# Graph attention layer on one core: the adjacency is cast and transposed by DMA instead of on TensorE

## The chip, the cores and the metric

The kernel runs on one core of one Trainium2 chip. Its metric is the device time of one execution, in microseconds (us); less is better.

## The reference: what is computed

There are N = 2048 nodes with D = 256 features and a symmetric 0/1 adjacency `adj` (2048 x 2048, f32, 16.8 MB).

```python
h0 = jnp.maximum(_layernorm(x, axis=-1), 0.0)
type_sum = adj @ h0                                  # both adjacencies are the same one
attn_a = sigmoid(concat([type_sum, h0], 1) @ Wa.T + ba)
attn_b = sigmoid(concat([type_sum, h0], 1) @ Wb.T + bb)
h = h0 @ W_sa
scores = (h @ a_sa[0, :D])[:, None] + (h @ a_sa[0, D:])[None, :]
e = where(adj != 0, exp(-leaky_relu(scores, 0.01)), 0.0)
x_a = (e / (e.sum(axis=1, keepdims=True) + 1e-05)) @ h
x_b = adj @ (h0 @ W_gcnb) + b_gcnb
out = x + sigmoid(attn_a * x_a + attn_b * x_b)
```

## The kernel before, in words

Every engine runs its own list of instructions, in an order written out by hand; semaphores join them. There are two phases.

**The first phase** (to about 50 us) makes what the sums need. x comes in 16 blocks of 128 nodes and is normalised (ACT and POOL, `normalise`), transposed on TensorE (`transpose_tokens`, L829), and multiplied by W_sa and by W_gcnb with the gate columns (`products`, L849). Values are kept as a high and a low f32r part: `g_hi`/`g_lo` for the convolution, `h_hi`/`h_lo` for the attention. ACT takes the high parts out of PSUM (`products_hi`), DVE the low ones (`products_lo`). `spread_sl` (L873) and `take_sl` (L454) lay the left score of every node along the free axis of all partitions. POOL also makes a copy of it times 0.01 (L330), since the leaky score is built as the smaller of two terms.

**The second phase** sums. The output is cut into 8 blocks of 256 rows (RB = 2 groups of 128). For each block the kernel goes over 8 tiles of 256 columns (TB = 2 times 128), with `n = s * 8 + t`. TensorE needs each tile with its columns on the partitions. For each tile:

- SP loads the adjacency as f32, 512 KB for two tiles (`load`, L277).
- TensorE transposes four 128x128 squares of it as bf16 into PSUM (`transpose_tile`, L886), two tiles at a time and four tiles ahead of their use.
- ACT copies that to f32r in SBUF (`take_adj`, L470, tile `adjT`).
- DVE builds the argument (`argument`, L634, twice 128x256), and ACT takes its exponential (`exponential`, L460, twice 128x256).
- POOL fills `e` with zeros (`clear`, L339); DVE copies the exponential into it where the transposed adjacency in PSUM is not zero (`select`, L646).
- ACT rounds it to `e_hi` (`high_part`, L475), POOL subtracts to `e_lo` (L347).
- TensorE runs 20 matmuls of 256 or 258 columns (`sum_tile`, L909 to L917): for each row group four for the convolution, then six for the attention.

`adjT`, `e`, `e_hi`, `e_lo`, `score` and the transposed adjacency have four buffers each. The accumulators, two PSUM banks for the convolution and two for the attention, have one. So TensorE begins row group r of the next block only when DVE has taken the convolution sum (`take_sums`, L665, `conv_ready`) and ACT the attention sum (`take_sums`, L492, `att_sum_ready`). Both engines do that behind tile 2 of the next block (TAKE = 2): ACT runs `exponential(3)`, the sum of group 0, `high_part(2)`, the sum of group 1; DVE runs `select(2)`, then its sums. After them come the gates (`weigh`), the blend (`blend`, L697, L705), a tanh (`squash`, L504), POOL's last two steps (L354, L359) and the store.

Of the kernel before, what the change touches and what calls it, by code (L numbers as in the profile page):

```python
# [4 lines left out]
P = 128  # L29


def graph_layer(nc, x, adj, w_sa, a_sa, w_gcnb, b_gcnb, wa, ba, wb, bb, out):
    f32, f32r = mybir.dt.float32, mybir.dt.float32r
    bf16, u16 = mybir.dt.bfloat16, mybir.dt.uint16
# [4 lines left out]
    DC = D // P  # L39
# [10 lines left out]
    LOAD = 2  # L50
    LOADS = TILES // LOAD
# [3 lines left out]
    RIGHT99, RIGHT01, LEFT = 2, 3, 4  # L55
    OWN = 6
    CAT = SELF + OWN
    CLEAR_AHEAD = 2
    RING = 4
    ERING = 4  # L60
    STAGE_AHEAD = 4
    STAGE_AT_ONCE = 2
# [10 lines left out]
    assert TILES % RING == 0 and TAKE < RING == STAGE_AHEAD and STORE + 1 < TILES  # L73
    assert TILES % STAGE_AT_ONCE == 0 and N == BLOCKS * ROWS

    with ExitStack() as ctx:
# [3 lines left out]
        def sem(name):  # L80
# [5 lines left out]
        ident_b = sb("ident_b", [P], bf16)  # L86
# [21 lines left out]
        neg_v = sb("neg_v", [DC, 2])  # L108
        neg_sl = sb("neg_sl", [N])
        neg_sl01 = sb("neg_sl01", [N])  # L110
# [6 lines left out]
        adj_sb = sb("adj_sb", [LOADS, RB, LOAD * TW])  # L117
# [22 lines left out]
        staged = [bank[4 + i][:, :].bitcast(bf16)[:, 0:TB * ROWS].rearrange("p (b r) -> p b r", b=TB)  # L140
                  for i in range(RING)]

        adj_b = adj_sb[:, :, :, :].bitcast(bf16).rearrange("p q r (j two) -> p q r j two", two=2)[:, :, :, :, 1]


# [6 lines left out]
        adj_loaded = [sem(f"adj_loaded{q}") for q in range(LOADS)]  # L152
        ident_cleared = sem("ident_cleared")
        ident_ready = sem("ident_ready")
        ident_b_ready = sem("ident_b_ready")
# [22 lines left out]
        sl01_ready = sem("sl01_ready")  # L178

        arg_ready = sem("arg_ready")  # L180
        exp_ready = sem("exp_ready")
        e_zeroed = sem("e_zeroed")
        tile_transposed = sem("tile_transposed")
# [29 lines left out]
        def later(s):  # L213

            return not isinstance(s, int) or s > 0

        def apart(engine, value):


            value = value if isinstance(value, int) else engine.to_reg(value)  # L220
            engine.wait_ge(ident_ready, 1)
            return value
# [28 lines left out]
        def ended(s, t):  # L251

            return isinstance(s, int) and s >= BLOCKS

        x_rows = x.rearrange("(b p) d -> p b d", p=P)
        adj_rows = adj.rearrange("(s r p) j -> s p r j", p=P, r=RB)
# [5 lines left out]
        def _(sp):  # L262
# [20 lines left out]
            def load_block(s):  # L283
                for q in range(LOADS):

                    sp.wait_ge(tile_transposed, TILES * (s - 1) + LOAD * (q + 1))
                    load(s, q)

            for q in range(LOADS):
                load(0, q)  # L290
            load_block(1)
            with sp.Fori(2, BLOCKS) as s:
                load_block(s)
                store(s - 2)
# [7 lines left out]
        def _(pool):  # L302
# [8 lines left out]
            nc.gpsimd.memset(w_cat[:, :, CAT - 1:CAT], 0.0)  # L311
            nc.gpsimd.memset(own_bias[:, 2:OWN], 0.0).then_inc(consts_ready, 1)
            pool.wait_ge(ident_ready, 1)
            nc.gpsimd.tensor_copy(ident_b[:, :], ident[:, :]).then_inc(ident_b_ready, 1)

# [10 lines left out]
            def scale_sl(g):  # L326

                pool.wait_ge(sl_taken, g + 1)
                tokens = slice(g * GW, (g + 1) * GW)
                nc.gpsimd.tensor_scalar(neg_sl01[:, tokens], neg_sl[:, tokens], SLOPE, 0.0,  # L330
                                        ALU.mult, ALU.add).then_inc(sl01_ready, 1)

            def clear(s, t):

                n = s * TILES + t
                used = apart(pool, n - ERING + 1)
                if later(s) or t >= ERING:
                    pool.wait_ge(e_lo_ready, used)
                nc.gpsimd.memset(e[:, t % ERING], 0.0).then_inc(e_zeroed, 1)  # L339

            def step(s, t):
                following = ahead_of(s, t, CLEAR_AHEAD)
                if not ended(*following):
                    clear(*following)

                pool.wait_ge(e_hi_ready, s * TILES + t + 1)
                nc.gpsimd.tensor_tensor(e_lo[:, t % RING], e[:, t % ERING], e_hi[:, t % RING].bitcast(f32),  # L347
                                        ALU.subtract).then_inc(e_lo_ready, 1)

            def finish(s):  # L350

                count = apart(pool, s + 1)
                pool.wait_ge(tanh_ready, count)
# [5 lines left out]
                nc.gpsimd.tensor_tensor(y[:, :, :], sig[:, :, :], x_sb[:, bass.ds(s * RB, RB), :],  # L359
# [21 lines left out]
            for t in range(CLEAR_AHEAD):  # L381
                clear(0, t)
            for g in range(2, GROUPS):
                for half in range(2):
                    normalise(g, half)
                scale_sl(g - 2)
            step(0, 0)
            scale_sl(GROUPS - 2)
            step(0, 1)
            scale_sl(GROUPS - 1)  # L390
            for t in range(2, STORE + 1):
                step(0, t)
# [14 lines left out]
        def _(act):  # L407
# [56 lines left out]
            def take_adj(s, t):  # L464
# [3 lines left out]
                if not isinstance(n, int) or n >= RING:  # L468
                    act.wait_ge(tile_summed, n - RING + 1)
# [520 lines left out]
```

## Time and profile before

| | us |
|---|---|
| median of 3 runs | 226.73 (225.35 to 227.27) |
| the profiled execution, its own time | 226.56 |
| its span, first to last instruction | 224.8 |
| TensorE busy in it | 211.4 |
| VectorE (DVE) busy | 183.4 |
| ScalarE (ACT) busy | 157.1 |
| GpSimd (POOL) busy | 144.3 |
| mean granted TensorE clock | 0.961 of full speed |

The busy time of an engine says how much it did, not whether it was waited for. The chain of waits says that: it goes back from the last instruction to what released it. A timeline row has the start, the length, engine, line, operation and names; the bracket tells how long the engine was idle ahead of it and what ended that. The length of one instruction overlaps the start of the next on the same engine, so what an instruction takes from its engine is the distance to the next start.

### The profile page before, as it was taken

How to read it: one execution, taken by the hardware profiler on the slowest of the kernel's cores; microseconds unless marked ns; L12 is line 12 of the kernel's file. 1: busy time of each engine (PE TensorE's matmuls, PEld its weight loads, DVE VectorE, ACT ScalarE, POOL GpSimd, SP SyncE). 2: the span in 40 equal slices, each digit the busy share in tenths (PEclk: the TensorE clock that was granted, in tenths of full speed). 3: DMA queues.
4: the chain of work that ended last, by engine and by line, in shares of the span. 5: the costliest groups of instructions: out<-in, count | busy, mean ns of one | idle time of the engine just before them, and what ended most of it. 6: DMA issues, size and time to landing. Idle time of an engine off the chain costs nothing.

```text
span 224.8 us, 5502 instructions
## 1 busy us (share of the span) xinstructions
PE 211.4 (94%) x1817; PEld 208.2 (93%) x1817; DVE 183.4 (82%) x404; ACT 157.1 (70%) x349; POOL 144.3 (64%) x176
## 2 busy tenths in 40 slices
PE   7369999999999999999999999999999999999990
PEld 6359998999999999999999999999999999999990
DVE  3197788968998998799789978997899799879425
ACT  2334679879978776778786977788778767787602
POOL 2343227219767669866976897589569956986650
PEclk9855999999999999999999999999999999999996
DMA  5695000233333321730462055207321631100011
GB/s 140 207 372 193 0 3 0 76 106 105 93 98 100 104 81 60 230 109 22 109 217 93 0 147 179 93 0 211 115 93 45 201 113 61 47 3 0 0 50 47
DMA packets 14164, 22.05 MB, mean 98 GB/s; under 512 B 1092, under 2 KB 5832, under 8 KB 14152
## 3 DMA queue, kind: packets, MB, share of 16 engines
q1 hardware_dynamic: 13712, 21.76, 30.6%
q10 hardware_dynamic: 440, 0.14, 0.2%
q8 instruction: 7, 0.11, 0.2%
q14 instruction: 5, 0.04, 0.1%
HBM read 19.80 MB, written 2.10 MB: 97 GB/s over the span
## 4 chain that ended last, share of the span: by engine, by line
PE 89%; DMA 4%; DVE 4%; issue 1%; SPq 1%; ACT 0%; DVEq 0%; ACTq 0%
PE bank L909 14%; PE bank L915 14%; PE bank L910 14%; PE bank L917 14%; PE bank L916 13%; PE bank L849 12%; PE bank L886 7%; DMA a_all<-in_L_gnn_a_sa_dram 4%; PE bank L829 1%; DVE dot_junk L728 1%; PE bank L873 1%; DVE hnT_lo L609 1%; DVE mixed L705 0%; SPq L265 0%; DVE stats L590 0%
## 5 line engine op out<-in xcount | busy, mean ns | idle before, releaser
L347 POOL TENSOR_TENSOR e_lo<-e,e_hi 128x512 fp32r<-128x512 f32 x64 | 86.1, 1345 | 45.0 <-ACT e_hi L475 44.8
L634 DVE SCALAR_TENSOR_TENSOR score<-neg_sl,own 128x256 f32 (+1 forms) x128 | 82.9, 686 | 0.0
L915 PE MATMUL bank<-h_hi,e_hi 128*128 128x258 f32 x256 | 72.6, 284 | 0.0
L917 PE MATMUL bank<-h_hi,e_lo 128*128 128x258 f32 x256 | 72.2, 282 | 0.0
L916 PE MATMUL bank<-h_lo,e_hi 128*128 128x256 f32 x256 | 71.9, 281 | 0.0
L909 PE MATMUL bank<-g_hi,adjT 128*128 128x258 f32 x256 | 69.7, 293 | 0.0
L910 PE MATMUL bank<-g_lo,adjT 128*128 128x258 f32 x256 | 67.3, 283 | 0.0
L646 DVE COPY_PREDICATED e<-bank,score 128x512 f32<-128x512 uint16 x64 | 48.3, 755 | 15.7 <-ACT adjT L470 15.6
L470 ACT ACTIVATE adjT<-bank 128x512 fp32r<-128x512 bf16 x64 | 38.1, 596 | 31.5 <-PE bank L917 30.5
L460 ACT ACTIVATE score<-score,own 128x256 f32<-128x256 f32 x128 | 57.7, 501 | 0.9 <-DVE score L634 0.7
L916 PEld LDWEIGHTS bank<-h_lo,e_hi 128*128 128x128 f32 x256 | 48.6, 190 | 0.0
L910 PEld LDWEIGHTS bank<-g_lo,adjT 128*128 128x128 f32 x256 | 48.5, 189 | 0.0
L917 PEld LDWEIGHTS bank<-h_hi,e_lo 128*128 128x128 f32 x256 | 48.4, 189 | 0.0
L909 PEld LDWEIGHTS bank<-g_hi,adjT 128*128 128x128 f32 x256 | 48.3, 189 | 0.1
L915 PEld LDWEIGHTS bank<-h_hi,e_hi 128*128 128x128 f32 x256 | 48.3, 189 | 0.0
L475 ACT ACTIVATE e_hi<-e 128x512 fp32r<-128x512 f32 x64 | 40.0, 624 | 3.2 <-DVE e L646 3.2
L339 POOL MEMSET e<- 128x512 f32 x65 | 34.1, 525 | 0.0
L886 PE MATMUL bank<-ident_b,adj_sb 128*128 128x128 bf16 x256 | 20.2, 220 | 0.0
L322 POOL TENSOR_SCALAR xn<-x_sb,rstd,neg_mean_rstd 128x256 f32<-128x256 f32 x12 | 7.3, 621 | 14.1 <-DVE neg_mean_rstd L602 14.0
L886 PEld LDWEIGHTS bank<-ident_b,adj_sb 128*128 128x128 bf16 x256 | 14.6, 98 | 1.5
L705 DVE SCALAR_TENSOR_TENSOR mixed<-att_sum,att_scale,conv_gated 128x256 f32<-128x256 f32 x16 | 14.4, 936 | 0.3
L849 PE MATMUL bank<-w_cat_hi,hnT_hi 128*128 128x264 f32 x32 | 10.6, 331 | 2.0 <-DVE hnT_lo L609 2.0
(74 smaller groups left out, 234.5 us busy)
## 6 DMA issues: line engine op xcount, KB each, us to landing
adj_sb<-in_adj_dram SPq DMA_DIRECT2D x32, 512.0 KB, 4.0
out_dram<-y SPq DMA_DIRECT2D x7, 256.0 KB, 2.2
x_sb<-in_x_dram SPq DMA_DIRECT2D x3, 512.0 KB, 11.1
x_sb<-in_x_dram SPq DMA_DIRECT2D x2, 256.0 KB, 2.9
w_sa_sb<-in_L_gnn_W_sa_dram SPq DMA_DIRECT2D x1, 256.0 KB, 6.5
a_all<-in_L_gnn_a_sa_dram SPq DMA_DIRECT2D x1, 256.0 KB, 8.9
w_cat<-in_L_gnn_W_gcnb_dram SPq DMA_DIRECT2D x1, 256.0 KB, 9.2
out_dram<-y SPq DMA_DIRECT2D x2, 128.0 KB, 1.7
```

What stands on the lines that cost most here:

```text
L347: nc.gpsimd.tensor_tensor(e_lo[:, t % RING], e[:, t % ERING], e_hi[:, t % RING].bitcast(f32), ALU.subtract).then_inc(e_lo_ready, 1)
L460: last = nc.scalar.activation(score[:, t % RING, b, :], score[:, t % RING, b, :], ACT.Exp, bias=own[:, j, RIGHT01:RIGHT01 + 1])
L470: nc.scalar.activation(adjT[:, t % RING], staged[t % RING], ACT.Copy).then_inc(adjT_ready, 1)
L475: nc.scalar.activation(e_hi[:, t % RING], e[:, t % ERING], ACT.Copy).then_inc(e_hi_ready, 1)
L634: last = nc.vector.scalar_tensor_tensor(score[:, t % RING, b, :], neg_sl[:, rows], own[:, j, RIGHT99:RIGHT99 + 1], neg_sl01[:, rows], ALU. ...
L646: nc.vector.copy_predicated(e[:, t % ERING], staged[t % RING].bitcast(u16), score[:, t % RING]).then_inc(e_ready, 1)
L886: last = nc.tensor.transpose(staged[t % RING][:, b, r * P:(r + 1) * P], adj_b[:, t // LOAD, r, c0:c0 + P], ident_b[:, :])
L909: nc.tensor.matmul(adj_acc[r][:, 0:SUM], a, g_hi[:, j, :], start=first, stop=False)
L910: last = nc.tensor.matmul(adj_acc[r][:, 0:SUM], a, g_lo[:, j, :], start=False, stop=final)
L915: nc.tensor.matmul(att_acc[r][:, 0:SUM], hi, h_hi[:, j, :], start=first, stop=False)
L916: nc.tensor.matmul(att_acc[r][:, 0:D], hi, h_lo[:, j, :], start=False, stop=False)
L917: last = nc.tensor.matmul(att_acc[r][:, 0:SUM], lo, h_hi[:, j, :], start=False, stop=final)
```

## The change

SP no longer loads the adjacency into SBUF. POOL issues eight DMAs (`cast`, 2 MB read and 1 MB written each), which copy 256 rows each as bf16 to a tensor in HBM, `adj_cast`. SP issues eight transposing DMAs (`turn`, 1 MB each), which bring such a block into SBUF with its columns on the partitions, `adj_colsT`, in three slots. TensorE's `transpose_tile` and ACT's `take_adj` are gone. POOL converts the bf16 tile to the f32r tile `adjT`. ACT makes the leaky score in one operation of its own (Prelu with a bias and a slope, twice 128x256) and then the exponential (once 128x512). DVE masks by a multiplication and a minimum, (adjacency times 3e38) min exponential, and makes `e_lo`. POOL's zero fill and 0.01 copies and DVE's arguments are gone. The loops over blocks are written out instead of run as hardware loops.

```diff
+        adj_cast = nc.dram_tensor("adj_cast", [N, N], bf16, kind="Internal").ap()
+        adj_colsT = sb("adj_colsT", [SLOTS, JB, ROWS], bf16)
...
         @block.sync
-            def load(s, q):
-                cols = slice(q * LOAD * TW, (q + 1) * LOAD * TW)
-                sp.dma_start(adj_sb[:, q, :, :], adj_rows[s, :, :, cols]).then_inc(adj_loaded[q], 16)
+            def turn(s):
+
+                sp.wait_ge(adj_casted[s], 16)
+                if s >= SLOTS:
+                    sp.wait_ge(adjT_ready, TILES * (s - SLOTS + 1))
+                    sp.wait_ge(e_ready, TILES * (s - SLOTS + 1))
+                sp.dma_start_transpose(adj_colsT[:, s % SLOTS, :, :], adj_cast[s * ROWS:(s + 1) * ROWS, :]
+                                       ).then_inc(adj_turned[s], 16)
...
+            for s in range(SLOTS):
+                turn(s)
+            for s in range(BLOCKS - 2):
+                store(s)
+                if s + SLOTS < BLOCKS:
+                    turn(s + SLOTS)
...
         @block.gpsimd
+            def cast(s):
+
+                nc.gpsimd.dma_start(adj_cast[s * ROWS:(s + 1) * ROWS, :], adj[s * ROWS:(s + 1) * ROWS, :]
+                                    ).then_inc(adj_casted[s], 16)
+
+            def step(s, t):
...
+                pool.wait_ge(adj_turned[s], 16)
+                if n >= RING:
+                    pool.wait_ge(tile_summed, n - RING + 1)
+                nc.gpsimd.tensor_copy(adjT[:, t % RING], adj_colsT[:, s % SLOTS, t * TB:(t + 1) * TB, :]
+                                      ).then_inc(adjT_ready, 1)
...
         @block.scalar
             def exponential(s, t):
-                act.wait_ge(arg_ready, s * TILES + t + 1)
+
+                n = s * TILES + t
+                if n >= RING:
+                    act.wait_ge(e_ready, n - RING + 1)
                 for b in range(TB):
                     j = t * TB + b
-                    last = nc.scalar.activation(score[:, t % RING, b, :], score[:, t % RING, b, :], ACT.Exp,
-                                                bias=own[:, j, RIGHT01:RIGHT01 + 1])
-                last.then_inc(exp_ready, 1)
...
+                    last = nc.scalar.activation(score[:, t % RING, b, :], sl_all[:, s * ROWS:(s + 1) * ROWS], ACT.Prelu,
+                                                bias=own[:, j, RIGHT:RIGHT + 1], alpha=SLOPE)
+                last.then_inc(leaky_ready, 1)
+                act.wait_ge(leaky_ready, n + 1)
+                nc.scalar.activation(score[:, t % RING], score[:, t % RING], ACT.Exp,
+                                     scale=-1.0).then_inc(exp_ready, 1)
...
         @block.vector
             def select(s, t):
+
+                count = s * TILES + t + 1
+                dve.wait_ge(adj_turned[s], 16)
+                dve.wait_ge(exp_ready, count)
+                if count > ERING:
+                    dve.wait_ge(e_lo_ready, count - ERING)
+                nc.vector.scalar_tensor_tensor(e[:, t % ERING], adj_colsT[:, s % SLOTS, t * TB:(t + 1) * TB, :], OPEN,
+                                               score[:, t % RING], ALU.mult, ALU.min).then_inc(e_ready, 1)
+
+            def low_part(s, t):
+
                 n = s * TILES + t
...
+                dve.wait_ge(e_hi_ready, n + 1)
+                if n >= RING:
+                    dve.wait_ge(tile_summed, n - RING + 1)
+                nc.vector.tensor_tensor(e_lo[:, t % RING], e[:, t % ERING], e_hi[:, t % RING].bitcast(f32),
+                                        ALU.subtract).then_inc(e_lo_ready, 1)
...
+                following = ahead_of(s, t, 1)
                 if not ended(*following):
-                    argument(*following)
-
-            def step(s, t):
-                select(s, t)
-                next_argument(s, t)
+                    select(*following)
+                low_part(s, t)
...
                 for at, t in body(s, BLEND + 1):
-                    select(at, t)
+                    step(at, t)
                     if t == TAKE:
                         take_sums(s)
-                    next_argument(at, t)
...
         @block.tensor
             def sum_tile(s, t):
                 n = s * TILES + t
 
+                pe.wait_ge(adjT_ready, n + 1)
                 pe.wait_ge(e_lo_ready, n + 1)
```

How the change moves instructions shows at three places. The first is DVE at the hand-over of a block, from the copy of tile 2 of block 1. Before:

```order
L646 COPY_PREDICATED e<-bank,score 128x512 [waits e_zeroed,adjT_ready,exp_ready,ident_ready]
L665 TENSOR_TENSOR conv<-bank,b_all 128x258 [waits adj_summed0]
L665 TENSOR_TENSOR conv<-bank,b_all 128x258 [waits adj_summed1]
L669 TENSOR_TENSOR logit<-conv,own 128x4 [waits conv_ready1,conv_ready0]
L634 SCALAR_TENSOR_TENSOR score<-neg_sl,own 128x256 [waits e_ready]
```

And after, where the first row is the mask of tile 3 and the second the low part of tile 2:

```order
L564 SCALAR_TENSOR_TENSOR e<-adj_colsT,score 128x512 [waits e_lo_ready,exp_ready,adj_turned1]
L573 TENSOR_TENSOR e_lo<-e,e_hi 128x512 [waits tile_summed,e_hi_ready]
L589 TENSOR_TENSOR conv<-bank,b_all 128x258 [waits adj_summed0]
L589 TENSOR_TENSOR conv<-bank,b_all 128x258 [waits adj_summed1]
L593 TENSOR_TENSOR logit<-conv,own 128x4 [waits conv_ready1,conv_ready0]
```

A row that waits for `e_hi_ready` now stands ahead of the two that take the convolution sums. The second place is ACT at the same hand-over, here as it is after the change; `high_part(2)` is the fifth row:

```order
L398 ACTIVATE score<-sl_all,own 128x256 [waits e_ready]
L398 ACTIVATE score<-sl_all,own 128x256
L402 ACTIVATE score<-score 128x512 [waits leaky_ready]
L427 ACTIVATE att_sum<-bank 128x258 [waits att_summed0]
L411 ACTIVATE e_hi<-e 128x512 [waits tile_summed,e_ready]
L427 ACTIVATE att_sum<-bank 128x258 [waits tile_summed]
L432 ACTIVATE exp_neg<-logit 128x4 [waits logit_ready]
```

Its order is that of before, without the copy of the adjacency; the exponential has three rows in place of two, the last of which waits for ACT's own semaphore. The third place is POOL in the first phase, after the change:

```order
L276 DMA adj_cast<-in_adj_dram 32x16384 [waits x_loaded4]
L270 TENSOR_SCALAR xn<-x_sb,rstd,neg_mean_rstd 128x256 [waits xn_transposed,rstd_ready]
...
L276 DMA adj_cast<-in_adj_dram 32x16384
...
L276 DMA adj_cast<-in_adj_dram 32x16384 x6
L285 CAST adjT<-adj_colsT 128x512 [waits adj_turned0] x4
L285 CAST adjT<-adj_colsT 128x512 [waits tile_summed,adj_turned0] x4
```

The first cast is issued behind the normalising of block group 1, the second behind that of group 2, the other six behind that of group 3 and ahead of the first conversion.

## Rows read from the trace of the kernel before

**Rows 1.** The page: span, busy time and share of four engines.

```profile
span 224.8 us, 5502 instructions
...
PE 211.4 (94%) x1817; PEld 208.2 (93%) x1817; DVE 183.4 (82%) x404; ACT 157.1 (70%) x349; POOL 144.3 (64%) x176
```

**Rows 2.** The chain in order of time: start, length (us), what; transposes and first sums.

```profile
35.79 0.22 PE bank L886 x4
...
49.74 0.45 PE bank L886 x8
50.19 0.32 PE bank L909
...
87.12 0.46 PE bank L886 x8
...
92.44 0.46 PE bank L886 x8
```

**Rows 3.** Timeline of PE where block 1 ends and block 2 begins.

```profile
90.96 0.28 PE L917 MATMUL bank<-h_hi,e_lo 128*128 128x258 f32 x1
...
92.16 0.28 PE L917 MATMUL bank<-h_hi,e_lo 128*128 128x258 f32 x1
92.28 0.62 PE L886 MATMUL bank<-ident_b,adj_sb 128*128 128x128 bf16 x8
```

**Rows 4.** Timeline of ACT: a squash, and a block's end with its sums.

```profile
102.33 0.62 ACT L504 ACTIVATE sig<-mixed 128x512 f32<-128x512 f32 x1
102.85 0.89 ACT L460 ACTIVATE score<-score,own 128x256 f32<-128x256 f32 x2
...
111.86 0.62 ACT L475 ACTIVATE e_hi<-e 128x512 fp32r<-128x512 f32 x1
112.38 0.90 ACT L460 ACTIVATE score<-score,own 128x256 f32<-128x256 f32 x2
113.18 0.37 ACT L492 ACTIVATE att_sum<-bank 128x258 f32<-128x258 f32 x1
113.45 0.62 ACT L475 ACTIVATE e_hi<-e 128x512 fp32r<-128x512 f32 x1
```

**Rows 5.** Timeline of DVE: two-input operations, the first select, a block's sums.

```profile
31.11 1.29 DVE L609 SCALAR_TENSOR_TENSOR hnT_lo<-bank,hnT_hi 128x512 fp32r<-128x512 f32 x2 [0.22 <-ACT hnT_hi L438]
...
41.41 0.73 DVE L646 COPY_PREDICATED e<-bank,score 128x512 f32<-128x512 uint16 x1
...
91.78 0.43 DVE L665 TENSOR_TENSOR conv<-bank,b_all 128x258 f32<-128x258 f32 x1
92.43 0.17 DVE L669 TENSOR_TENSOR logit<-conv,own 128x4 f32<-128x4 f32 x1 [0.22 <-DVE conv L665]
```

**Rows 6.** The line of DVE's arguments: duration ns min/median/max, first and last start us.

```profile
L634 DVE SCALAR_TENSOR_TENSOR score<-neg_sl,own x128: 460/476/1407, 34.8 to 208.5; 128x256 f32 x96, 128x256 f32<-128x256 f32 x32
```

**Rows 7.** Timeline of POOL: normalising, the 0.01 copy, the final addition.

```profile
18.71 1.09 POOL L322 TENSOR_SCALAR xn<-x_sb,rstd,neg_mean_rstd 128x256 f32<-128x256 f32 x2 [3.13 <-DVE neg_mean_rstd L602]
...
26.50 2.16 POOL L322 TENSOR_SCALAR xn<-x_sb,rstd,neg_mean_rstd 128x256 f32<-128x256 f32 x4 [5.78 <-DVE neg_mean_rstd L602]
29.29 0.62 POOL L330 TENSOR_SCALAR neg_sl<-neg_sl 128x512 f32<-128x512 f32 x1 [0.63 <-ACT neg_sl L454]
...
35.02 2.98 POOL L322 TENSOR_SCALAR xn<-x_sb,rstd,neg_mean_rstd 128x256 f32<-128x256 f32 x4 [5.11 <-DVE neg_mean_rstd L602]
...
107.16 1.29 POOL L359 TENSOR_TENSOR y<-sig,x_sb 128x512 f32<-128x512 f32 x1 [0.28 <-POOL sig L354]
```

**Rows 8.** DMA: GB/s in 40 slices; then issues: KB each, median us to landing.

```profile
GB/s 140 207 372 193 0 3 0 76 106 105 93 98 100 104 81 60 230 109 22 109 217 93 0 147 179 93 0 211 115 93 45 201 113 61 47 3 0 0 50 47
...
adj_sb<-in_adj_dram SPq DMA_DIRECT2D x32, 512.0 KB, 4.0
...
x_sb<-in_x_dram SPq DMA_DIRECT2D x3, 512.0 KB, 11.1
```

**Rows 9.** The adjacency's DMA issues on SP: ns min/median/max, first and last start.

```profile
L277 SPq DMA_DIRECT2D adj_sb<-in_adj_dram x32: 367/373/2932, 6.7 to 183.5; - x32
```

More of the change, by code:

```diff
@@ L33, in graph_layer @@
     f32, f32r = mybir.dt.float32, mybir.dt.float32r
-    bf16, u16 = mybir.dt.bfloat16, mybir.dt.uint16
+    bf16 = mybir.dt.bfloat16
     ALU, ACT = mybir.AluOpType, mybir.ActivationFunctionType
@@ L151, in graph_layer @@
         rows_loaded = sem("rows_loaded")
-        adj_loaded = [sem(f"adj_loaded{q}") for q in range(LOADS)]
+        adj_casted = [sem(f"adj_casted{s}") for s in range(BLOCKS)]
+        adj_turned = [sem(f"adj_turned{s}") for s in range(BLOCKS)]
         ident_cleared = sem("ident_cleared")
         ident_ready = sem("ident_ready")
-        ident_b_ready = sem("ident_b_ready")
         consts_ready = sem("consts_ready")
@@ L213, in later @@
         def later(s):
[L215 to L222, printed above, removed]
+            return s > 0
         def body(s, ahead):
@@ L324, in normalise @@
                 last.then_inc(xn_ready[half], 1)
[L326 to L333, printed above, removed]
-                n = s * TILES + t
[L336 to L339, printed above, removed]
-            def step(s, t):
[L342 to L348, printed above, removed]
+            def cast(s):
+                nc.gpsimd.dma_start(adj_cast[s * ROWS:(s + 1) * ROWS, :], adj[s * ROWS:(s + 1) * ROWS, :]
+                                    ).then_inc(adj_casted[s], 16)
+            def step(s, t):
+                n = s * TILES + t
+                pool.wait_ge(adj_turned[s], 16)
[3 more added lines that the diff above has]
+                                      ).then_inc(adjT_ready, 1)
             def finish(s):
-                count = apart(pool, s + 1)
-                pool.wait_ge(tanh_ready, count)
+                pool.wait_ge(tanh_ready, s + 1)
                 nc.gpsimd.tensor_scalar(sig[:, :, :], sig[:, :, :], 0.5, 0.5, ALU.mult,
@@ L380, in _ @@
             normalise(1, 1)
-            for t in range(CLEAR_AHEAD):
-                clear(0, t)
+            pool.wait_ge(x_loaded[-1], 16)
+            cast(0)
             for g in range(2, GROUPS):
@@ L385, in _ @@
                     normalise(g, half)
[L386 to L391, printed above, removed]
+                cast(g - 1)
+            for s in range(GROUPS - 1, BLOCKS):
+                cast(s)
+            for t in range(STORE + 1):
                 step(0, t)
@@ L395, in _ @@
             finish(0)
-            with pool.Fori(1, BLOCKS - 1) as s:
+            for s in range(1, BLOCKS - 1):
                 for at, t in body(s, STORE + 1):
@@ L567, in _ @@
             run(0)
-            with act.Fori(1, BLOCKS - 1) as s:
+            for s in range(1, BLOCKS - 1):
                 run(s)
@@ L624, in products_lo @@
                                             h_hi[:, j, 0:D].bitcast(f32), ALU.subtract).then_inc(unit_lo_taken, 1)
-            def argument(s, t):
-                if later(s) or t >= RING:
-                    dve.wait_ge(e_ready, s * TILES + t - RING + 1)
-                rows = bass.ds(s * ROWS, ROWS)
-                for b in range(TB):
-                    j = t * TB + b
-                    last = nc.vector.scalar_tensor_tensor(score[:, t % RING, b, :], neg_sl[:, rows],
-                                                          own[:, j, RIGHT99:RIGHT99 + 1], neg_sl01[:, rows],
-                                                          ALU.add, ALU.min)
-                last.then_inc(arg_ready, 1)
@@ L669, in take_sums @@
                 nc.vector.tensor_tensor(logit[:, rows, :], conv[:, rows, GATE:GATE + 2],
-                                        own[:, bass.ds(s * RB + rows.start, len(blocks)), 0:2],
+                                        own[:, s * RB + rows.start:s * RB + rows.stop, 0:2],
                                         ALU.add).then_inc(logit_ready, 1)
@@ L777, in _ @@
             select(0, 0)
-            argument(0, 2)
             products_lo(11)
             products_lo(12)
-            select(0, 1)
+            step(0, 0)
             products_lo(13, 14, 15)
-            argument(0, 3)
-            for t in range(2, BLEND + 1):
+            for t in range(1, BLEND + 1):
                 step(0, t)
             run(0)
-            dve.wait_ge(sl01_ready, GROUPS)
-            with dve.Fori(1, BLOCKS - 1) as s:
+            for s in range(1, BLOCKS - 1):
                 run(s)
@@ L954, in sum_block @@
                 for t in range(TILES):
-                    if t % STAGE_AT_ONCE == 0:
-                        for k in range(STAGE_AT_ONCE):
-                            following = ahead_of(s, t, STAGE_AHEAD + k)
-                            if not ended(*following):
-                                transpose_tile(*following)
                     sum_tile(s, t)
             sum_block(0)
-            with pe.Fori(1, BLOCKS - 1) as s:
+            for s in range(1, BLOCKS - 1):
                 sum_block(s)
```

101 lines of the change are left out of this document (18 added, 83 removed).

## The prediction

> **What bounds the kernel now.** I read the page first: TensorE is busy 211.4 of 224.8 us, DVE 183.4, ACT 157.1, POOL 144.3 [rows 1]. Since a busy time does not say who waits, the chain of waits came next. From 50.19 us on it is an unbroken run of TensorE: every two tiles it holds one piece of eight adjacency transposes, 0.46 us, and these pieces are 5.32 us apart (87.12 to 92.44) [rows 2]. So two tiles cost TensorE 5.32 us, of which 4.86 are the 40 matmuls of the sums, and a block of eight tiles costs 4 x 5.32 = 21.28 us, or 19.44 without transposes. Everything else hides behind that. The timelines then show how closely: at the end of block 1 TensorE starts its last sum at 92.16 and goes on with transposes at 92.28 [rows 3], with no gap for handing over the accumulators.
>
> **What goes.** 30 pieces of eight transposes in the second phase (one for each pair of tiles, bar the last two) at 0.46 us [rows 2]: 13.8 us, all on the path. Four tiles are transposed in the first phase at 0.22 to 0.24 us [rows 2], 0.9 us. There ACT gets more work between the products: three exponentials of 1.64 (below) for 0.80 are 2.5 us more, and two copies of the adjacency less are 1.0 us. I set both against each other, 0, with ends of -0.9 and +1.5.
>
> **What it costs at each block's end.** This is the term the order rows of the change show. Conv sums are now taken by DVE behind `low_part(2)`, which waits for `e_hi` of tile 2, which ACT makes only after the attention sum of group 0. From the trace: group 0's last attention matmul is ten matmuls of 0.12 us ahead of the end, so it ends at 92.16 + 0.28 - 10 x 0.12 = 91.24 [rows 3]. ACT starts the sum 0.06 later, its `e_hi` 0.27 after that (113.18 to 113.45), and that lasts 0.62 [rows 4]: 92.19. DVE's `low_part` starts at 92.25. Its price, two SBUF inputs of 512 columns, is nearest to `hnT_lo`, two of which last 1.29 together [rows 5], so 0.61 to the next start. The sum of group 0 takes 0.43 [rows 5]: it ends at 93.29, and TensorE begins the new block at about 93.34 instead of going on at 92.28. That is 1.06 us in each of seven hand-overs, 7.4 us. Before, eight transposes stood there and DVE waited for nothing of ACT. The ends: 0 if the order costs nothing, and 1.7 each if POOL's conversion holds the low part up by its own 0.6.
>
> **What has to fit beside TensorE.** A block now lasts 19.44 + 1.06 = 20.5 us.
> ACT: per tile a pair of leaky scores (0.90 until both are done), a wait for its own semaphore, an exponential of 512 columns (the tanh of the same form takes 102.33 to 102.85, 0.52) and `e_hi` (0.52) [rows 4]. The wait has no row on ACT; DVE waits 0.22 so between conv and logit [rows 5]. A tile is 0.90 + 0.22 + 0.52 + 0.52 = 2.16. To this comes a stretch of 2.93 at the hand-over: ACT cannot go on until the gates' logit, which ends at 94.01: after 93.29 come group 1's sum (0.43, of which 0.1 overlaps), 0.22 of waiting and 0.17, and with the small exponential it is free at 94.17, 2.93 after 91.24. Then eight tiles' worth of 2.16 (the squash, 0.52, takes the place of the one `e_hi` already made) give 20.2 us. That is 0.3 less than TensorE's 20.5: it fits, narrowly. Ends of the wait: 0.03 and 0.5, from 18.7 to 22.5 us.
> DVE: twice 0.61 for eight tiles are 9.8, and with sums, gates and blend (about 3.3) 13 us. Two-input operations of DVE have stretched beside POOL: the arguments take 476 ns in the median and up to 1407 [rows 6]. Doubling `select` and `low_part` makes 23 us, too much, but POOL now runs 0.6 us per tile next to them in place of 1.3, so I take it that it fits.
> POOL: one conversion of 512 columns, nearest the 0.01 copy of 0.62 [rows 7], and the two last steps, 7 us of 20.5.
>
> **The first block.** Nothing in the trace casts or transposes by DMA, and this is the largest unknown. The first cast is issued behind the normalising that ends at 19.8 [rows 7]. It moves 2 MB in. Fast end: the best slice of the page, 372 GB/s, 5.6 us. Slow end: four loads of 512 KB at 4.0, one by one, 16 us; 240 GB/s (the mean of the page's first three slices) in between gives 8.7 [rows 8]. With 1.5 for issue and landing I take 30. The transpose of 1 MB: 2.8 us at 372 GB/s, 8 by two loads at 4.0, and 22.2 by two of the queued x loads at 11.1 [rows 8]. I take 8, as the second cast (behind the normalising that ends at 28.7) runs beside it: it lands at 38. It is needed where DVE's first `select` stands, 41.41 [rows 5]; until then it costs nothing. With the slow ends it lands at 46 to 60.
> The later blocks have 20.5 us each and three slots. The last six casts are issued behind 38.0 [rows 7], in a row: at 0.37 each, SP's price for an issue, 2 us, at its slowest, 2.93 [rows 9], 18. POOL's first conversion is due at about 49, so the slow end would cost 7 us and the fast one nothing; I take nothing.
>
> The Trainium skill has two prices for the transpose. "DMA: Bandwidth & Descriptors", section "Latency and other measured facts", gives 261 GB/s for an awkward transposing DMA and 350 to 400 for a contiguous one; by that 1 MB is 4 us at most and the sum is unchanged. "VectorE: DVE Perf Modes", section "The three transpose paths", gives 1309 ns for one 128x128 square of bf16; a block has 32, and one after another they would be 42 us, which is rival 3. No row here bears either out.
>
> **The sum**, against the profiled execution: 226.56 - 13.8 + 7.4 = 220.2. To it I add 0.8, since ACT has only 0.3 us per block to spare and `e_hi` behind the blend may cost it a little. **221 us.** The median of the runs, 226.73, is 0.17 above that execution, which is nothing here. A measurement of this kernel tells about 1% (2.3 us) from no change.
>
> **Rivals.**
> 1. *ACT becomes the bound.* If the wait for its own semaphore is 0.4 instead of 0.22, ACT's block is 2.93 + 8 x 2.34 = 21.65, 1.15 above TensorE's, and the time 220.2 + 7 x 1.15 = 228. It speaks for this that the margin is 0.3 us; against it that the longest such wait in the rows is 0.28 (POOL, ahead of the final addition [rows 7]). Chance 0.12, mostly within 1%.
> 2. *The first adjacency block is late: slower.* DVE's first `select` and ACT's first `high_part` stand between parts of `products`, so a late landing holds the whole first phase up, one for one. From 41.4 + (226.6 - 220.2) = 48 us on the kernel is slower than before; landing at 54, it takes 233. For it: the block passes through HBM twice, behind a wait for x and POOL's normalising, and what comes free afterwards cannot catch up behind a full TensorE. Against: DMA is idle from 22 to 39 us before (the 0 and 3 GB/s of the slices [rows 8]), and the sixteen engines are all free. Late issue of the conversions, 7 us, belongs here. Chance 0.20: 0.03 faster, 0.05 same, 0.12 slower.
> 3. *Transposes or casts do not keep up at all.* If each transposing DMA takes T, the last lands at 30 + 8 T, and block 7 and the tail follow: before they last from 50.19 + 7 x 21.28 = 199.15 to 224.8, less 0.9 of transposes and plus 1.8 outside the span, 26.5. It decides from T = 20.5; with 22.2 (the x loads' rate) the time is 234. Chance 0.13, all slower. By the skill's price per square, named above, T would be 42 and the time 30 + 336 + 26 = 392; I give that 0.02 of the 0.13.
> 4. *No gap at the hand-over*, TensorE alone decides: 226.56 - 13.8 = 212.8, 212 with the first phase. It needs ACT and DVE to be free of the order shown. Chance 0.05.
>
> **How the numbers follow.** The forecast itself (TensorE with gaps, first block in time) has 0.50 and reaches from 217.5 to 224.3. Faster: 0.50 + 0.05 + 0.03 = 0.58. Same: 0.09 of rival 1 and 0.05 of rival 2, 0.14. Slower: 0.03 + 0.12 + 0.13 = 0.28. The range from 217 to 234 leaves out rival 4 (0.05), most of rival 3 (0.09) and the far end of rival 2 (0.04), 0.18.
>
> **What would show it.** In the new profile: no L886 in the chain; 4.86 us for two tiles; a gap of about 1 us ahead of the first sum of each block, released by DVE's conv; the first transposed block landing by 41 us; ACT's exponential starting about 0.2 us behind the leaky scores, and ACT idle less than 1 us per tile. The prediction is wrong if TensorE waits for `e_lo` or `adjT` inside a block (ACT, DVE or POOL the bound), if DVE sits in front of its first `select` waiting for a DMA, or if the gap at the hand-over is missing.

## The result, and where the time went

The changed kernel takes **230.35 us** (median of 10 runs, 229.49 to 232.27); the kernel before takes 225.86 (10 runs, 225.07 to 227.27). The ratio is 1.0205, with a 95% interval from 1.0168 to 1.0242: the change makes the kernel slower by about 4.5 us, where I had forecast 221. Here and below a median is over all runs of a kernel, and a ratio leaves disturbed ones out.

The page of the changed kernel: span, busy time, granted clock, DMA, two queues (packets, MB, share of sixteen engines' span) and the chain by engine.

```profile
span 227.5 us, 4426 instructions
...
PE 199.4 (88%) x1561; PEld 196.0 (86%) x1561; DVE 157.4 (69%) x337; ACT 163.3 (72%) x349; POOL 89.5 (39%) x113
...
PEclk9857999889997699999999999999999999999997
DMA  5555869988979400910280073019005600100101
...
q1 hardware_dynamic: 38032, 13.37, 25.4%
q0 software_dynamic: 384, 8.39, 17.9%
...
PE 59%; DMA 24%; SPq 5%; DVE 4%; POOL 3%; ACT 2%; issue 1%; POOLq 0%; DVEq 0%; ACTq 0%
```

Against [rows 1], TensorE is busy 12.0 us less and the span is 2.7 longer. The chain, all TensorE from 50.19 before [rows 2], is now DMA for a quarter. Where it is DMA, the chain itself shows (start, length, what):

```profile
18.68 8.28 DMA adj_cast<-in_adj_dram
26.97 0.02 issue
26.98 8.94 SPq L234
35.92 0.05 issue
35.97 36.30 DMA adj_colsT<-adj_cast
72.28 0.02 issue
72.30 0.70 DVE e L564
...
78.66 0.35 DVE conv L589
79.01 0.25 issue
79.26 0.36 PE bank L811
```

The second transpose, issued at 35.97, lands at 72.3. That is 36.3 us for 1 MB, nearly two whole blocks. Behind it stands the first `select` of block 1. The waits give the totals (us, times, longest):

```profile
POOL adjT L285 <- DMA adj_colsT<-adj_cast: 14.8, 2, 10.0
...
DVE e L564 <- DMA adj_colsT<-adj_cast: 12.4, 2, 8.7
...
PE bank L811 <- DVE e_lo L573: 5.3, 1, 5.3
```

There are exactly two such waits. The timelines of DVE and TensorE show both, and what TensorE does behind each:

```profile
43.10 0.69 DVE L564 SCALAR_TENSOR_TENSOR e<-adj_colsT,score 128x512 f32<-128x512 bf16 x1 [3.70 <-DMA adj_colsT<-adj_cast]
...
44.34 1.09 PE L787 MATMUL bank<-ident,own 128*128 128x128 f32 x4 [3.42 <-DVE g_lo L550]
45.08 0.57 PE L763 MATMUL bank<-w_cat_hi,hnT_hi 128*128 128x262 f32 x1
...
51.81 0.36 PE L811 MATMUL bank<-g_hi,adjT 128*128 128x258 f32 x1
...
72.30 0.69 DVE L564 SCALAR_TENSOR_TENSOR e<-adj_colsT,score 128x512 f32<-128x512 bf16 x1 [8.69 <-DMA adj_colsT<-adj_cast]
...
74.15 0.55 PE L811 MATMUL bank<-g_hi,adjT 128*128 128x258 f32 x1 [5.32 <-DVE e_lo L573]
...
74.50 0.42 PE L812 MATMUL bank<-g_lo,adjT 128*128 128x258 f32 x1
74.72 0.42 PE L811 MATMUL bank<-g_hi,adjT 128*128 128x258 f32 x1
```

TensorE idles 3.42 us for the first and 5.32 for the second. After each pause its matmuls start 0.22 us apart (74.50 to 74.72) instead of 0.12: that is the granted clock. Behind the first pause it is 0.74 in the window from 45 to 50 us, behind the second 0.67 from 75 to 80, and 1.00 in the next window each time. In shorter windows it is 0.50, the lower of its two levels (1.2 instead of 2.4 GHz), from 44.3 to 47.3 and from 74.1 to 78.3. The 19 matmuls from 74.15 to 78.36 take 4.21 us, 1.9 more than 19 x 0.12. The last matmul before the pause starts at 68.55, so the pause takes 74.15 - 68.55 - 0.12 = 5.48 us. The second wait therefore costs 5.5 + 1.9 us, of which the next hand-over gives back 0.5 (0.90 from 78.36 to 79.26, instead of the 1.40 of the later ones): 6.9. Block 0 lasts from 51.81 to 79.26, 27.45 us, and the later blocks 20.54, which is the same 6.9.

The whole account against the 220.2 us of my sum: the first sum at 51.81 instead of 50.19 is 1.6; block 0 at 27.45 instead of 20.5 is 7.0; six further blocks of 20.54 (79.26 to 202.48) are 0.2; the last block and the tail are 0.6. Together 9.4, and 229.63 - 220.2 = 9.43.

### The profile page after: what moved, and what is told of

Read it like the earlier page. It is cut to its first block, busy times and chain, and to the rows that moved or that the text cites. A ratio compares the mean times of both kernels' runs of the same rounds, so it can differ in the third digit from the quotient of the medians.

```text
span 227.5 us, 4426 instructions
## 1 busy us (share of the span) xinstructions
PE 199.4 (88%) x1561; PEld 196.0 (86%) x1561; DVE 157.4 (69%) x337; ACT 163.3 (72%) x349; POOL 89.5 (39%) x113
## 3 DMA queue, kind: packets, MB, share of 16 engines
q0 software_dynamic: 384, 8.39, 17.9%
## 4 chain that ended last, share of the span: by engine, by line
PE 59%; DMA 24%; SPq 5%; DVE 4%; POOL 3%; ACT 2%; issue 1%; POOLq 0%; DVEq 0%; ACTq 0%
DMA adj_colsT<-adj_cast 16%; PE bank L811 12%; PE bank L812 12%; PE bank L817 12%; PE bank L819 12%; PE bank L818 12%; DMA x_sb<-in_x_dram 5%; SPq L234 4%; DMA adj_cast<-in_adj_dram 4%; POOL adjT L285 2%; ACT e_hi L411 1%; DVE stats L521 1%; ACT score L398 1%; DVE hnT_lo L540 1%; DVE mixed L629 0%
## 5 line engine op out<-in xcount | busy, mean ns | idle before, releaser
L285 POOL CAST adjT<-adj_colsT 128x512 fp32r<-128x512 bf16 x64 | 58.3, 915 | 101.5 <-PE bank L819 86.6
L564 DVE SCALAR_TENSOR_TENSOR e<-adj_colsT,score 128x512 f32<-128x512 bf16 x64 | 55.0, 859 | 39.0 <-ACT score L402 13.4
L818 PE MATMUL bank<-h_lo,e_hi 128*128 128x256 f32 x256 | 72.3, 282 | 0.0
L398 ACT ACTIVATE score<-sl_all,own 128x256 f32<-128x256 f32 x128 | 57.3, 495 | 0.0
L573 DVE TENSOR_TENSOR e_lo<-e,e_hi 128x512 fp32r<-128x512 f32 x64 | 51.1, 800 | 5.6 <-ACT e_hi L411 5.6
L402 ACT ACTIVATE score<-score 128x512 f32<-128x512 f32 x64 | 40.5, 632 | 2.0
L427 ACT ACTIVATE att_sum<-bank 128x258 f32<-128x258 f32 x16 | 6.2, 386 | 13.4 <-PE bank L819 13.4
L763 PE MATMUL bank<-w_cat_hi,hnT_hi 128*128 128x262 f32 x32 | 10.7, 335 | 1.1 <-DVE hnT_lo L540 1.1
L439 ACT ACTIVATE sig<-mixed 128x512 f32<-128x512 f32 (+1 forms) x9 | 5.3, 584 | 8.2 <-DVE mixed L629 8.2
L763 PE MATMUL bank<-w_cat_hi,hnT_lo 128*128 128x262 f32 x32 | 9.9, 310 | 0.0
L763 PE MATMUL bank<-w_cat_lo,hnT_hi 128*128 128x262 f32 x32 | 9.9, 310 | 0.0
```

What stands on the lines that cost most here:

```text
L285: nc.gpsimd.tensor_copy(adjT[:, t % RING], adj_colsT[:, s % SLOTS, t * TB:(t + 1) * TB, :]).then_inc(adjT_ready, 1)
L398: last = nc.scalar.activation(score[:, t % RING, b, :], sl_all[:, s * ROWS:(s + 1) * ROWS], ACT.Prelu, bias=own[:, j, RIGHT:RIGHT + 1], al ...
L402: nc.scalar.activation(score[:, t % RING], score[:, t % RING], ACT.Exp, scale=-1.0).then_inc(exp_ready, 1)
L564: nc.vector.scalar_tensor_tensor(e[:, t % ERING], adj_colsT[:, s % SLOTS, t * TB:(t + 1) * TB, :], OPEN, score[:, t % RING], ALU.mult, ALU ...
L573: nc.vector.tensor_tensor(e_lo[:, t % RING], e[:, t % ERING], e_hi[:, t % RING].bitcast(f32), ALU.subtract).then_inc(e_lo_ready, 1)
L763: last = nc.tensor.matmul(unit_bank(u)[:, 0:width], lhs[:, c, :], rhs[:, c, :], start=c == 0 and i == 0, stop=c == DC - 1 and i == 2)
```

## The experiments

The theory after the result, (A): the casts are the cause. Six of them, 2 MB in and 1 MB out each, are issued in a row at 35.3 us, fill all sixteen DMA engines for some 30 us (the profile gives a DMA share of 0.99 from 43 to 60 us and 0.95 from 60 to 72), and the transposes, which share these engines, crawl. The page gives a cast its price: 17.9% of 227.5 us for eight are 5.1 us of all engines each. The rival, (B): a transposing DMA is slow in itself, and the order of the casts changes nothing. A second question was my hand-over term.

**Pacing the casts.** POOL issues casts 0 and 1 as before, and cast s + 2 in the middle of block s.

```diff
+                if t == 4 and s + 2 < BLOCKS:
+                    cast(s + 2)
...
-                cast(g - 1)
-            for s in range(GROUPS - 1, BLOCKS):
-                cast(s)
+                if g - 1 < 2:
+                    cast(g - 1)
```

> The third to eighth cast are no longer issued in a row behind the normalising of group 3: the cast of block s+2 is issued behind the conversion of tile 4 of block s. Theory A (the six casts keep the 16 DMA engines busy, and the transposes of blocks 0 and 1 share them): the second transpose takes 8 to 12 us instead of 36.3, DVE waits for no DMA at block 1 (8.7 us before), the first transpose lands at 38 to 40 instead of 43.1, and the time falls from 230.35 by 7.1 (block 1) and 1 to 3 (block 0), to 220 to 222. Rival B (two transposing DMAs in a row hold each other up in SP's queue, whatever the casts do): the second still takes over 30 us and the time stays at 228 or more. Rival C (the transposes are slow because they read what was just written): as B.

Measured: **216.83 us**, ratio to the kernel before 0.9596 (0.9536 to 0.9655). The line of the transposes (issue in ns min/median/max, then us to landing), first of the changed kernel, then with paced casts:

```profile
L234 SPq DMA_TRANSPOSE adj_colsT<-adj_cast x8: 4469/4941/34007, 27.0 to 172.9; - x8
...
DMA to landing us min/median/max: 6.5/7.9/36.3
```

```profile
L234 SPq DMA_TRANSPOSE adj_colsT<-adj_cast x8: 4252/4588/7272, 27.3 to 158.9; - x8
...
DMA to landing us min/median/max: 6.3/7.5/10.1
```

The same eight transposes in the same order on the same queue now take 10.1 us at most: (B) falls. So does rival C: here too the first transpose is issued the moment cast 0 has landed (27.34), and it takes 10.1. The timelines of DVE and TensorE with paced casts:

```profile
37.42 0.69 DVE L565 SCALAR_TENSOR_TENSOR e<-adj_colsT,score 128x512 f32<-128x512 bf16 x1 [0.25 <-DMA adj_colsT<-adj_cast]
...
44.66 0.36 PE L812 MATMUL bank<-g_hi,adjT 128*128 128x258 f32 x1
...
65.13 0.36 PE L812 MATMUL bank<-g_hi,adjT 128*128 128x258 f32 x1 [1.06 <-POOL adjT L285]
```

Against the changed kernel the first sum is 7.15 us earlier and block 0 is 20.47 instead of 27.45, 6.98 less. These two are 14.1 of the 14.3 us between the profiled executions (229.63 and 215.3). My expectation was 4 us too high, since the first phase now ends 5.5 us ahead of that of the kernel before (44.66 against 50.19), where I had both alike.

**Three casts in a row instead of six.** This separates the two waits.

```diff
+                if t == 4 and GROUPS < s + 4 < BLOCKS:
+                    cast(s + 4)
...
-            for s in range(GROUPS - 1, BLOCKS):
+            for s in range(GROUPS - 1, GROUPS + 1):
                 cast(s)
```

> The changed kernel with three casts in a row in place of six, the other three spread over blocks 1 to 3. Theory A (the second transpose gets its share of the DMA engines beside the casts until they are done): it takes about half of the excess, 36.3 - 10 = 26 us, so 20 to 25 us, and lands at 56 to 61, before block 1 needs it at about 70; what is left is the late first block: 221 to 224. Rival B (the length of the burst does not matter, only that there are casts in flight): over 30 us and 228 or more.

Measured: **222.81 us** (0.987, 0.9782 to 0.9958), as expected. Its first transpose takes 15.6 us and its second 21.8:

```profile
42.36 0.69 DVE L566 SCALAR_TENSOR_TENSOR e<-adj_colsT,score 128x512 f32<-128x512 bf16 x1 [5.08 <-DMA adj_colsT<-adj_cast]
...
51.59 0.36 PE L813 MATMUL bank<-g_hi,adjT 128*128 128x258 f32 x1 [0.41 <-DVE h_lo L556]
```

Only the first wait is left, and the first sum is as late as in the changed kernel (51.59 and 51.81); block 1 begins 20.47 later (72.06). So the first wait costs 222.81 - 216.83 = 6.0 us by the medians and the second 230.35 - 222.81 = 7.5; the profiled executions (215.3, 222.35, 229.63) give 7.1 and 7.3. These runs fit one account: a transpose issued behind a row of casts lands when their work and its own are done, 5.1 us for each cast from the row's first issue and then 6.5, the shortest landing of the changed kernel. With six casts from 35.27 that gives 72.4 (measured 72.3), with three from 33.16 it gives 55.0 (measured 56.6). The kernel of the hand-over edit below has the six from 37.63, which gives 74.7 (measured 75.0). How the engines divide their time between queues the trace does not show, so the account fits and no more is claimed.

**Six casts in a row, but later.** In one kernel they wait until the first transpose has landed, in the other until the second has and tile 3 of block 0 is converted.

```diff
+            pool.wait_ge(adj_turned[0], 16)
+            for s in range(2, BLOCKS):
                 cast(s)
```

> The six casts in a row, but only behind the landing of the first transposed block. It parts the 13.5 us that pacing brings. Block 0 is then on time (first sum at 44 to 45), the second transpose runs beside the burst (30 to 38 us) and lands at 68 to 75, where block 1 is due at 64: 221 to 227. If instead the late first block was all of it, 217.

```diff
+                if s == 0 and t == 3:
+                    pool.wait_ge(adj_turned[1], 16)
+                    for k in range(2, BLOCKS):
+                        cast(k)
```

> The six casts are issued in a row as in the changed kernel, but only behind the conversion of tile 3 of block 0 and once the second transpose has landed. Theory A: the burst costs nothing by itself, only through what it runs beside; the third transpose may take 20 to 35 us but has 40 us of room, so 220 to 222 as for the paced casts. Rival (a burst of this size hurts whenever it is issued, because it also slows stores, instruction fetches or POOL): 224 or more.

Measured: **218.94** (0.9738, 0.9651 to 0.9825) and **218.30** (0.9689, 0.9617 to 0.9762). The third transpose suffers in both. In the later one it is issued at 50.98 and lands 29.5 us after that, at 80.5; the casts began at 43.53, and the account above gives 80.6. For the other it gives 75.2, measured 76.4. DVE's row for block 2 in the later one:

```profile
80.52 0.69 DVE L567 SCALAR_TENSOR_TENSOR e<-adj_colsT,score 128x512 f32<-128x512 bf16 x1 [2.17 <-DMA adj_colsT<-adj_cast]
```

The row of casts costs as much transfer time as before, but now mostly when no transpose is needed soon. The third transpose had not the 40 us of room that I gave it but 27 (50.98 to 78.35, when DVE begins to wait), 2.2 too few. That the time is 1.5 above the paced kernel's fits this, though the runs spread by more. The first kernel did better than I expected because its second transpose was already issued (34.2 us) when the casts came at 38.1, and took 11.9 us. DVE waits for DMA only 0.7 us there. It is still 2.1 behind the paced kernel, and its timelines of POOL and DVE show a likely reason:

```profile
38.08 2.97 POOL L276 DMA_DIRECT2D adj_cast<-in_adj_dram  x6 [4.99 <-DMA adj_colsT<-adj_cast]
41.03 2.28 POOL L285 CAST adjT<-adj_colsT 128x512 fp32r<-128x512 bf16 x4
```

```profile
40.82 3.04 DVE L575 TENSOR_TENSOR e_lo<-e,e_hi 128x512 fp32r<-128x512 f32 x1
```

One subtraction, 0.68 us alone, takes 3.04 and ends 0.55 after POOL's four conversions. It is 2.4 longer than alone, and the first sum is 2.46 later than with paced casts (47.12). That the one makes the other fits in size; no run was made to show it.

**The hand-over.** DVE takes `select(3)`, then the sums of the block, and `low_part(2)` only after them.

```diff
-                    step(at, t)
                     if t == TAKE:
+                        select(*ahead_of(at, t, 1))
                         take_sums(s)
+                        low_part(at, t)
+                    else:
+                        step(at, t)
```

> Only DVE's order at a hand-over is changed: select of tile 3, then the convolution sums, then the low part of tile 2. Theory: the gap of 1.1 us ahead of the first sum of a block comes from the low part standing ahead of the convolution sum. Blocks 2 to 6 then last 19.4 to 19.7 us instead of 20.54, and the time falls by 6 to 7, to 223 to 225, since the late second transpose stays. Rival (POOL's conversion is what releases TensorE there, as the trace of the changed kernel names it): the block stays at 20.5 and the time at 230.

Measured: **221.57 us** (0.9783, 0.9723 to 0.9842), 8.8 below the changed kernel (9.5 by the two ratios); I had expected 223 to 225. Blocks last 19.2 us instead of the 19.4 to 19.7 that I expected, 1.3 less than in the changed kernel, 9 us for seven. Its second transpose still takes 36.1 us, so the two faults are separate. With both edits:

> Both edits together. If theory A and the theory of the order hold, they add up: 213 to 216, below both kernels. Rival: with the gap gone ACT becomes the bound, as its block of 2.9 + 8 x 2.0 us leaves little; then blocks last 20 us or more and the time is 217 or more.

Measured: **207.97 us** (0.9238, 0.9168 to 0.9307), 8.9 below pacing alone (8.0 by the profiled executions) and below the 213 to 216 that I expected: pacing alone was already 3 to 5 below my 220 to 222, and a block is 19.2. The rival, ACT as the bound, falls. This beats both kernels: 17.8 us under the kernel before, measured beside it at 225.75. The hand-over of block 1 to 2 on TensorE, in the changed kernel and in this one:

```profile
98.41 0.28 PE L819 MATMUL bank<-h_hi,e_lo 128*128 128x258 f32 x1
99.81 0.36 PE L811 MATMUL bank<-g_hi,adjT 128*128 128x258 f32 x1 [1.12 <-POOL adjT L285]
```

```profile
84.20 0.28 PE L823 MATMUL bank<-h_hi,e_lo 128*128 128x258 f32 x1
84.32 0.28 PE L815 MATMUL bank<-g_hi,adjT 128*128 128x258 f32 x1
```

The first pair starts 1.40 apart, the second 0.12. DVE's rows at the first of them are:

```profile
98.53 0.69 DVE L573 TENSOR_TENSOR e_lo<-e,e_hi 128x512 fp32r<-128x512 f32 x1 [0.84 <-ACT e_hi L411]
99.14 0.75 DVE L589 TENSOR_TENSOR conv<-bank,b_all 128x258 f32<-128x258 f32 x2
```

The low part waits for ACT's `e_hi`, and the convolution sum stands behind it. TensorE's bracket names POOL, but `conv` is what TensorE waited for: here and in the hand-over at 79.26, where POOL's conversion ends after TensorE has begun, TensorE starts 0.67 to 0.68 us after the start of DVE's `conv`. Two windows, one block of the changed kernel and 19.40 us of this one, whose block is 19.2 (84.32 to 103.49) (length, then busy PE, PEld, DVE, ACT, POOL, granted clock, DMA share, GB/s):

```profile
99.81:120.35 20.54, 19.41 (x161) 19.24 (x161) 16.04 (x29) 17.35 (x36) 9.67 (x10) 1.00 0.29 65
```

```profile
81.40:100.80 19.40, 19.40 (x164) 19.40 (x163) 16.26 (x30) 17.24 (x37) 9.25 (x11) 1.00 0.59 129
```

TensorE fills the whole window; the DMA share, 0.29 in the changed kernel, is 0.59, since a cast now runs beside these sums, and TensorE loses nothing by it.

**An earlier first cast.** On top of both edits, cast 0 is the first work of POOL, ahead of the loads' landing.

```diff
+            cast(0)
             split_w_sa(0)
...
-            pool.wait_ge(x_loaded[-1], 16)
-            cast(0)
```

> The paced and reordered kernel (207.97), with the first cast issued at the start of POOL's list, without its wait for x. Theory: there the first transposed block is no longer late (DVE waited 0.25 us for it with paced casts), so nothing is left to win, and the cast of 2 MB runs beside the loads of x and the weights: the first products start later by up to 3 us. 208 to 211. Rival (the first block's landing at 37 still holds the first phase up): 205 to 207.

Measured: **213.28 us** (0.9439, 0.9372 to 0.9507), 5.3 worse than without it. I had expected 208 to 211. The DMA issues (KB, us to landing) without and with the early cast:

```profile
w_sa_sb<-in_L_gnn_W_sa_dram SPq DMA_DIRECT2D x1, 256.0 KB, 7.1
a_all<-in_L_gnn_a_sa_dram SPq DMA_DIRECT2D x1, 256.0 KB, 9.6
```

```profile
w_sa_sb<-in_L_gnn_W_sa_dram SPq DMA_DIRECT2D x1, 256.0 KB, 11.5
a_all<-in_L_gnn_a_sa_dram SPq DMA_DIRECT2D x1, 256.0 KB, 14.0
```

The weights land 4.4 us later and TensorE's first product starts at 21.51 instead of 16.23. Those first 24 products also run slower, 4.64 us instead of 3.13, for a reason that stays open. It is the same fault at another place: 2 MB nobody needs yet, ahead of 256 KB that everybody waits for.

**The kernel before, with its first four adjacency loads held until x has landed.** The paced kernel starts its sums 5.5 us before the kernel before does. Part of it is the clock: the first 24 products take 5.54 us there and 3.14 with paced casts. I asked whether the adjacency loads among those of x cause it.

```diff
+            sp.wait_ge(x_loaded[-1], 16)
             for q in range(LOADS):
```

> The kernel before, with its first four adjacency loads held until all of x has landed. In the changed kernels the first products start at 15.5 us (before: 17.0) and run at full clock from there. Theory (the 2 MB of adjacency loads beside x and the weights delay the first phase of before): products start 1 us or more earlier and the time is 221 to 224. Rival (the 1.5 us are DVE's three extra scalings of the weight columns, and the clock follows them): 225 to 227.

Measured: **225.87 us** (0.9908, 0.9848 to 0.9969), with runs from 222.56 to 228.05. The profiled execution is one at 226.07; its chain, and then that of the kernel with paced casts, have:

```profile
16.50 5.54 PE bank L850 x24
```

```profile
15.54 3.14 PE bank L764 x24
```

The products start 0.5 us earlier, where the theory wanted 1 or more, and the time is the rival's, though that does not show the rival's cause. In this execution they still run slowly. The three shortest runs, 222.56 to 223.03, have a mean granted clock of 0.988 to 0.991, the longer ones 0.968 to 0.984; of the 13 runs of the kernel before beside it one is like that (223.85 at 0.988). So holding the loads back doesn't give the fast products by itself; whether it makes them likelier these runs leave unclear. The changed kernel runs its first 24 products slowly too (15.96 to 20.86, 4.9 us), at a granted clock of 0.50 from 15 to 20 us, though up to there its instructions are those of the paced one, which ran them at 1.00. What decides it stays open. At the first wait it costs the changed kernel little: the kernel with three casts reaches its first `select` at 37.28 and the changed one at 39.40, and both wait there for the first transpose, until 42.36 and 43.10. At the second wait it may cost more. The changed kernel's row of casts starts at 35.27, that of the kernel with three casts at 33.16; by the account above, starting 2.1 earlier would let the second transpose land 2.1 earlier. So up to 2 of the 7.5 us of the second wait may belong to the slow products and not to the casts; no run parts them.

## Why the prediction was wrong, point by point

**The step that failed** is the last one of "The first block". I counted for the six casts their issue (2 us; measured 2.98, 0.50 each) and wrote that later blocks have 20.5 us each and three slots. I gave the casts no transfer time at all beside the transposes. I had the pieces: cast 0 alone at 8.7 us, so six in a row were some 50 us of DMA by my own price, issued at 38, while the second block's mask was due at about 63 (72.30 less the 8.69 of waiting). Rival 3 only looked at transposes in series; rival 2 only at the first block. The Trainium skill, "DMA: Bandwidth & Descriptors", section "Issuing engines are not separate DMA queues", says that DMAs of all issuers run on the same 16 engines and interleave. The trace agrees, with 36.3 us for a transpose beside six casts and 6.3 to 10.1 beside one at most. By that rule I should have put the casts and the transposes into one sum. One of the signs that I had named came true, DVE waiting for a DMA in front of its first `select` (3.70 us).

**The first cast**: forecast landed at 30, with 8.7 us of transfer and 1.5 of issue and landing from 19.8; it was issued at 18.68 and landed at 26.97, 8.28 in all. It was 3 us earlier than I said, so this term is not what went wrong.

**The first transpose**: forecast 8 us, landing at 38; measured 16.1 and 43.1. Its undisturbed price was right (7.9 in the median, 6.5 at the shortest), and with paced casts it takes 10.1 beside the second cast. It was needed earlier than I said, too: the first `select` was not due at 41.41 but at 37.2 (paced) to 39.4. I had taken the old first phase as a clock for the new one. Rival 2's threshold of 48 us was therefore wrong: the block landed at 43.1, well under it, and still cost 6.0 us, more than its own 3.7 us of waiting, since TensorE's slow matmuls and the products queued behind `select` come on top. How the 6.0 divide is read from the timelines and no run shows it.

**The first phase**, set at 0 with ends of -0.9 and +1.5: without the waits it is 5.5 us shorter (44.66 against 50.19). Outside my range. The products start 1.5 us earlier (15.54 against 17.03), the faster first 24 are 2.4, and the other 1.6 lie in the transposes, copies and exponentials in between, which I did not part.

**The 13.8 us of transposes** went: no L886 is left, and a block is 160 matmuls at 0.12, 19.2 us, where my subtraction gave 19.44. So the transposes had cost 2.1 us in a block of before (21.28 less 19.2), not 1.84.

**The hand-over**, 1.06 each: the gap is there and is 1.28 (1.40 less the normal 0.12). The 0.2 more is the time from `conv` to TensorE, 0.68 against my 0.48. It and the 0.24 too much in the block cancel: a block is 20.54, I had 20.5. Seven gaps of 1.28 are 9.0; taking them out gave 8.8 and 8.9 us. My term was 7.4.

**ACT**: a tile is 2.00 (1.98 to 2.00 elsewhere), not 2.16, as these rows of a block of the changed kernel show:

```profile
113.37 0.63 ACT L411 ACTIVATE e_hi<-e 128x512 fp32r<-128x512 f32 x1
113.91 0.90 ACT L398 ACTIVATE score<-sl_all,own 128x256 f32<-128x256 f32 x2
114.84 0.63 ACT L402 ACTIVATE score<-score 128x512 f32<-128x512 f32 x1
115.37 0.62 ACT L411 ACTIVATE e_hi<-e 128x512 fp32r<-128x512 f32 x1
```

From 113.91 to 114.84 is 0.90 + 0.03: the wait for ACT's own semaphore is 0.03, the lower of my ends, not the 0.22 that DVE showed. ACT's block is 17.3 of busy time, rival 1 fell, and the 0.8 us that I added for it was not there.

**Rival 3 and the Trainium skill's prices**: a transpose takes 6.3 to 8 us undisturbed, far from the 20.5 from which rival 3 would decide. So the 4 us worked out from the Trainium skill's "DMA: Bandwidth & Descriptors" is too low here, and the 42 us worked out from its "VectorE: DVE Perf Modes" is five to seven times too high.

**The chances**: rival 2 carried slower with 0.12 and 0.20 in all. The right mechanism was this one plus a second late block, which no case held. The range, up to 234, contained the time, but by luck: its upper part stood there for rivals 1 to 3, none of which happened as I told it. The sign was wrong.

## What to carry to other kernels

Sum up the transfer time of everything that is issued ahead of a needed DMA, on whichever queue, and ask when the needed one then lands; an issue that costs its engine 0.5 us can cost the DMA engines 5. Issue bulk transfers one per stage, as far ahead as the buffers ask and no further: here that alone turned 230.35 into 216.83 us. And when a change puts an instruction that waits for another engine ahead of the one that frees an accumulator, swap the two: one reordering on DVE was worth 8 to 9 us.

## What the runs showed of the hardware

- A pause of TensorE costs more than its length: behind idle times of 3.4 and 5.3 us the granted clock was 0.50 (matmuls 0.22 us apart instead of 0.12) and the matmuls took some 1.5 and 1.9 us longer until it came back.
- A transpose of 1 MB from HBM (256 x 2048 bf16) holds SP's queue 4.2 to 4.9 us at the least, lands after 6.3 to 7.9 (the shortest with paced casts, the median of the changed kernel), and held the queue for 34 us beside six casts. What stands behind it on SP waited as long: the third transpose was issued only then.
- A two-input operation of DVE and a run of POOL conversions hold each other up. With six casts behind the first landing, DVE's subtraction took 3.04 us instead of 0.68, that is until the whole run of four had ended. With paced casts `select` (37.42) begins just ahead of the same run (37.45): it takes its usual 0.69, and the run takes 2.81 instead of 2.28. The Trainium skill, "SBUF — State Buffer", section "SBUF: two separate sides", has the pair of ports that the two engines share held for a whole instruction by the one that starts first. The case with paced casts agrees, with POOL 0.53 us longer. The subtraction does not as its rows stand: it begins 0.2 us ahead of the conversions (40.82 and 41.03) and is the one held, over four of them (2.28 us). This is read from single rows, and no run was made for it.
